# Attention scores per head in row strips of 32, and fp32 value products in column strips of 32

### Which function is being tuned?

```python
qh = q.reshape(b, s, 4, 4, 32).transpose(0, 2, 3, 1, 4)        # q = layernorm(x), 16 x 128 x 512
kh = k.reshape(b, s, 4, 32).transpose(0, 2, 1, 3)              # k = v = ctx, 16 x 128 x 128
vh = v.reshape(b, s, 4, 32).transpose(0, 2, 1, 3)
probs = softmax(einsum('bghsd,bgtd->bghst', qh, kh) / sqrt(32))
out = einsum('bghst,bgtd->bghsd', probs, vh)
out = out.transpose(0, 3, 1, 2, 4).reshape(b, s, 512) @ Wc.T + bc
x = x + tanh(g_xattn) * out
x = x + tanh(g_ffn) * ffn(layernorm(x))    # ffn: the router's 2 of 16 experts, and a shared expert
```

### What does the change do?

Each score product now takes one head: 32 rows of the queries against 32 rows of the keys, 128 columns, placed in the row strip of TensorE that holds that head (`tile_position`). Two heads of different strips alternate, and write to different banks. The keys are a dense 128 x 128 per group, in two buffers, with no zeros. A bank now holds one head index of all four groups. The value products become four fp32 products, one for each group, each into its own 32 rows of the bank and its own column strip; they wait for all four copies of the transposed probabilities. The copies of high, low and full parts become one copy per bank, and the padding of values is gone. The router writes to the projection's bank, after the attention has been added, and stands behind the last transpose.

```diff
-        probsT_high = nc.alloc_sbuf_tensor_at("probsT_high", [P, NG, D], F32R, offset=experts_at + 2 * HG * D * 4)
-        probsT_low = nc.alloc_sbuf_tensor_at("probsT_low", [P, NG, D], F32R, offset=gathered_at)
-        v_parts = nc.alloc_sbuf_tensor_at("v_parts", [P, 2, 2, NG * (P + HD)], F32R, offset=experts_at + 3 * HG * D * 4)
-
-
-        used = [3 * HG * D + 4 * NG * (P + HD)]
+        used = [2 * HG * D]
...
-        k_diag = own(NG * HG * P)
+        probsT = own(NG * D).rearrange("p (g n) -> p g n", g=NG)
+        keys = own(2 * NG * P).rearrange("p (u n) -> p u n", u=2)
...
+            def load_values(b, u):
...
-                need(sp, v_padded, b - 1)
+                need(sp, pv_done, b - 1)
...
+            def load_keys(b, u):
+
+                need(sp, scored, b * NG - NG)
                 apart(sp)
-                kd = k_diag.rearrange("p (g j t) -> p g j t", g=NG, j=HG)
+                need(sp, keys_loaded, b * (16 * HG))
+                apart(sp)
                 for j in range(HG):
-                    sp.dma_start(kd[j * HD:(j + 1) * HD, :, j, :].rearrange("p g t -> p g t"),
-                                 key_tiles[bass.ds(b, 1)].rearrange("a d (g t) -> (a d) g t", g=NG)).then_inc(keys_loaded, 16)
+                    sp.dma_start(keys[j * HD:(j + 1) * HD, u, :],
+                                 key_tiles[bass.ds(b, 1)].rearrange("a d n -> (a d) n")).then_inc(keys_loaded, 16)
...
-            def pad_values(b, u):
-
-                need(pool, ctx_loaded, b * 16 + 16)
-                need(pool, pv_done, b - 1)
-                apart(pool)
-                values = ctxs[:, u, :].rearrange("p (g d) -> p g d", g=NG)
-                padded = v_parts[:, u, :, :].rearrange("p w (g c) -> p w g c", g=NG)[:, :, :, 0:HD]
-                pool.tensor_copy(padded[:, 0], values).then_inc(v_high, 1)
-                need(pool, v_high, b + 1)
-                pool.tensor_tensor(padded[:, 1], values, padded[:, 0].bitcast(F32), ALU.subtract).then_inc(v_padded, 1)
-
-            def low_of_pT(b, g):
-                need(pool, pT_full[g], b + 1)
-                need(pool, pv_done, b)
-                pool.tensor_tensor(probsT_low[:, g, :], probsT_full, probsT_high[:, g, :].bitcast(F32),
-                                   ALU.subtract).then_inc(pT_low[g], 1)
...
-            def pv_high(b, g, u):
-                need(pe, pT_high[g], b + 1)
-                if g == 0:
-                    need(pe, v_padded, b + 1)
-                    need(pe, oT_low, b)
-                for part in range(2):
-                    pe.matmul(out_bank[:, :], v_parts[:, u, part, g * P:(g + 1) * P], probsT_high[:, g, :],
-                              start=(g == 0 and part == 0), stop=False)
-
-            def pv_low(b, g, u):
-                need(pe, pT_low[g], b + 1)
-                mm = pe.matmul(out_bank[:, :], v_parts[:, u, 0, g * P:(g + 1) * P], probsT_low[:, g, :],
-                               start=False, stop=(g == NG - 1))
-                if g == NG - 1:
-                    mm.then_inc(pv_done, 1)
+            def attend(b, u):
+                need(pe, oT_low, b)
+                need(pe, ctx_loaded, b * 16 + 16)
+                for j in range(HG):
+                    need(pe, pT_saved[j], b + 1)
+                turned = probsT.rearrange("p j (g s) -> p g j s", g=NG)
+                for g in range(NG):
+                    rows = slice(g * HD, (g + 1) * HD)
+                    mm = pe.matmul(out_bank[rows, :], ctxs[:, u, rows],
+                                   turned[:, g, :, :], start=True, stop=True, tile_position=(0, g * HD))
+                mm.then_inc(pv_done, 1)
...
-                need(pe, exped, NG * (min(i, B) if isinstance(i, int) else i) - 1)
+                need(pe, x1_done, b + 2 if not isinstance(i, int) or has(i, 2) else B)
                 need(pe, logits_saved, b)
                 for c in range(DC):
-                    mm = pe.matmul(bank[2][0:E + 1, 0:P], gates[:, c, :], xnT[:, c, bass.ds(b * P, P)],
+                    mm = pe.matmul(wc_bank[0:E + 1, 0:P], gates[:, c, :], xnT[:, c, bass.ds(b * P, P)],
                                    start=(c == 0), stop=(c == DC - 1))
                 mm.then_inc(logits_done, 1)
 
-            def scores(i, u, groups):
+            def scores(i, u, first):
                 need(pe, qT_saved, i + 1)
                 need(pe, keys_loaded, i * (16 * HG) + 16 * HG)
-                for g in groups:
-                    need(pe, exped, i * NG + g + 1 - NG)
-                    if g == 2:
-                        need(pe, logits_saved, i - LAG + 1)
-                    pe.matmul(bank[g][:, :], qT[:, u, g * P:(g + 1) * P], k_diag[:, g * D:(g + 1) * D],
-                              start=True, stop=True).then_inc(scored, 1)
+                pair = (first, first + 1)
+                for j in pair:
+                    need(pe, exped, i * HG + j + 1 - HG)
+                for g in range(NG):
+                    for j in pair:
+                        rows = slice(j * HD, (j + 1) * HD)
+                        mm = pe.matmul(bank[j][:, g * P:(g + 1) * P], qT[rows, u, g * P:(g + 1) * P],
+                                       keys[rows, u, g * P:(g + 1) * P], start=True, stop=True, tile_position=(j * HD, 0))
+                        if g == NG - 1:
+                            mm.then_inc(scored, 1)
...
-                    need(pe, pT_full[2], i - 1)
+                    need(pe, pT_saved[2], i - 1)
                     p_transpose(b, 0)
                     if has(i, 3):
                         need(pe, x2T_saved, i - 2)
                     else:
                         need(pe, qT_saved, i + 1)
                     p_transpose(b, 1)
+                if has(i, 1):
+                    need(pe, pT_saved[0], b + 1)
+                    p_transpose(b, 2)
+                if has(i, 0):
+                    scores(i, u, 0)
+                if has(i, 1):
+                    need(pe, pT_saved[1], b + 1)
+                    p_transpose(b, 3)
                 if has(i, 3):
                     if isinstance(i, int) and i == 3:
                         pe.wait_ge(loaded, 16 * 5)
                     router(i - 3, i)
                 if has(i, 1):
-                    pv_high(i - 1, 0, v)
-                    pv_low(i - 1, 0, v)
-                if has(i, 0):
-                    scores(i, u, (0,))
-                if has(i, 1):
-                    p_transpose(b, 2)
-                if has(i, 0):
-                    scores(i, u, (1,))
-                if has(i, 1):
-                    need(pe, pT_full[1], b + 1)
-                    p_transpose(b, 3)
-                if has(i, 0):
-                    scores(i, u, (2,))
-                if has(i, 1):
-                    pv_high(b, 1, v)
-                    pv_low(b, 1, v)
-                    pv_high(b, 2, v)
-                    pv_high(b, 3, v)
-                    pv_low(b, 2, v)
-                    pv_low(b, 3, v)
+                    attend(b, v)
...
-                nc.scalar.activation(probsT_high[:, g, :], turn[1 - g % 2][:, :], ACT.Copy).then_inc(pT_high[g], 1)
-                if g in (1, 2):
-                    need(act, pT_low[3 - g], b if g == 1 else b + 1)
-                    nc.scalar.activation(probsT_full, turn[1 - g % 2][:, :], ACT.Copy).then_inc(pT_full[g], 1)
+                nc.scalar.activation(probsT[:, g, :], turn[1 - g % 2][:, :], ACT.Copy).then_inc(pT_saved[g], 1)
...
-                    save_pT(i - 2, 2)
...
-                need(dve, pT_high[g], b + 1)
-                need(dve, pv_done, b)
-                nc.vector.tensor_tensor(probsT_low[:, g, :], turn[1 - g % 2][:, :], probsT_high[:, g, :].bitcast(F32),
-                                        ALU.subtract).then_inc(pT_low[g], 1)
+                nc.vector.tensor_copy(probsT[:, g, :], turn[1 - g % 2][:, :]).then_inc(pT_saved[g], 1)
...
-                if has(i, 2):
-                    low_of_pT(i - 2, 3)
...
-                    low_of_pT(i - 1, 0)
...
+                if has(i, 2):
+                    mean_x1(i - 2)
+                    scale_x1(i - 2)
+                if has(i, 1):
+                    save_pT(i - 1, 2)
                 if has(i, 3):
                     need(dve, logits_done, i - 2)
                     nc.vector.tensor_copy(logitsT[0:E + 1, bass.ds((i - 3) * P, P)],
-                                          bank[2][0:E + 1, 0:P]).then_inc(logits_saved, 1)
-                if has(i, 2):
-                    mean_x1(i - 2)
-                    scale_x1(i - 2)
+                                          wc_bank[0:E + 1, 0:P]).then_inc(logits_saved, 1)
```

More of the change, by code:

```diff
@@ L154, in flamingo_block @@
         xn = tile_hot_f32[:, 0:2 * D].rearrange("p (u n) -> p u n", u=2)
-        probsT_full = tile_hot_f32[:, 2 * D:3 * D]
         token_f = own(NT)
@@ L196, in flamingo_block @@
         keys_loaded = sem("keys_loaded")
-        v_high, v_padded = sem("v_high"), sem("v_padded")
```

(44 more changed lines are left out.)

### What did one profiled run look like?

One profiled execution on the slowest core, in us unless ns is written; L12 is line 12 of the kernel. 1 busy time (PEld: TensorE's weight loads), 2 busy tenths in 40 slices (PEclk: granted clock), 3 DMA queues, 4 the chain that ended last, 5 costly groups with the idle time before them and its releaser, 6 DMA issues.

```text
span 544.1 us, 9463 instructions
## 1 busy us (share of the span) xinstructions
PE 518.8 (95%) x2314; PEld 358.9 (66%) x2315; DVE 310.7 (57%) x704; ACT 232.0 (43%) x781; POOL 244.3 (45%) x317
## 2 busy tenths in 40 slices
PE   1899999999999999889999999999999999999997
PEld 0366777777777776444456666666666658888885
DVE  5577777777777777379233333333333367884723
ACT  4667777777777776130012222222222253211310
POOL 2768777767777776200323323333333007771000
PEclk9899999999999999999999999999999999999999
DMA  6214612222222210186735555455555327782202
GB/s 167 67 45 145 216 63 63 63 63 64 70 69 69 81 40 20 39 334 284 287 139 156 155 151 151 140 147 147 154 151 154 117 79 211 230 265 67 77 0 77
DMA packets 35431, 68.22 MB, mean 125 GB/s; under 512 B 5520, under 2 KB 15760, under 8 KB 35152
## 3 DMA queue, kind: packets, MB, share of 16 engines
q1 hardware_dynamic: 29088, 47.23, 24.7%
q0 software_dynamic: 6320, 20.71, 14.5%
HBM read 47.22 MB, written 20.71 MB: 125 GB/s over the span
## 4 chain that ended last, share of the span: by engine, by line
PE 91%; DVE 2%; POOL 1%; SPq 1%; issue 1%; DMA 1%; ACT 0%; DVEq 0%; POOLq 0%
PE bank L685 17%; PE bank L712 17%; PE bank L463 11%; PE bank L538 10%; PE bank L700 7%; PE bank L510 6%; PE bank L480 5%; PE bank L596 3%; PE bank L515 3%; PE bank L527 3%; PE bank L485 3%; PE bank L603 3%; PE bank L612 3%; PE bank L678 2%; DMA xs<-x 1%
## 5 line engine op out<-in xcount | busy, mean ns | idle before, releaser
L685 PE MATMUL bank<-experts,shared 128*128 x376 | 93.3, 391 | 1.6 <-ACT shared L843 1.0
L777 ACT ACTIVATE experts<-bank,experts 128x128 f32<-128x128 f32 x256 | 90.2, 382 | 4.1 <-DVE experts L916 4.1
L374 POOL TENSOR_TENSOR experts<-experts 128x512 f32<-128x512 f32 x64 | 66.0, 1042 | 51.8 <-DVE experts L922 51.8
L685 PEld LDWEIGHTS bank<-experts,shared 128*128 128x128 f32 x376 | 67.6, 189 | 19.0 <-issue 11.6
L538 PE MATMUL bank<-experts 128*128 128x512 f32 x128 | 68.9, 625 | 5.4 <-DMA experts<-keys_t 4.9
L463 PEld LDWEIGHTS bank<-ident,experts 128*128 128x128 f32 x384 | 47.4, 142 | 33.4 <-issue 18.6
L463 PE MATMUL bank<-ident,experts 128*128 128x128 f32 x384 | 56.1, 276 | 8.4 <-POOL experts L406 6.5
L440 POOL DMA_INDIRECT gathered<-xn_dram,tokens_now x47 | 46.3, 985 | 38.5 <-POOL tokens_now L437 38.5
L839 ACT ACTIVATE silu_c<-bank 128x128 f32<-128x128 f32 x47 | 13.0, 278 | 114.5 <-PE bank L685 114.5
L712 PE MATMUL bank<-x_parts,ws_parts 128*128 128x512 f32 x264 | 61.7, 391 | 0.0
L777 ACT ACTIVATION_READ_ACCUMULATOR experts<-bank,experts 128x1 f32 x256 | 57.0, 222 | 0.0
(11 more groups left out here) (142 smaller groups left out, 819.9 us busy)
## 6 DMA issues: line engine op xcount, KB each, us to landing
y_dram<-shared SPq DMA_DIRECT2D x47, 256.0 KB
xs<-x SPq DMA_DIRECT2D x16, 256.0 KB, 2.7
experts<-keys_t SPq DMA_DIRECT2D x64, 64.0 KB, 2.2
xn_dram<-experts SPq DMA_DIRECT2D x16, 256.0 KB, 2.2
experts<-w_t SPq DMA_DIRECT2D x1, 4096.0 KB, 13.3
out<-xs SPq DMA_DIRECT2D x16, 256.0 KB, 2.8
experts<-ctx SPq DMA_DIRECT2D x16, 64.0 KB, 2.3
ws_down<-wc_t SPq DMA_DIRECT2D x1, 1024.0 KB, 6.5
```

The costliest lines, as they stand in the source:

```text
L374: pool.tensor_tensor(p4, p4, s4, ALU.mult).then_inc(normed, 1)
L685: mm = pe.matmul(bank[4 + v][:, 0:2 * I], xgT[:, v, c * P:(c + 1) * P], w13[:, bass.ds(e_up * DC + c, 1), :], start=(c == 0), stop=(c == D ...
L777: last = nc.scalar.activation(probs[:, h * P:(h + 1) * P], bank[g][:, j * P:(j + 1) * P], ACT.Exp, bias=neg_max[:, h:h + 1], accum_out=row ...
```

### What were the times without the change?

| | |
|---|---|
| measured time | 547.68 us |
| span of the profiled execution | 544.1 us |
| TensorE matmul busy, whole span | 518.8 us (95%) |
| L538 scores (x128 records, two for each of 64 products) | 68.9 us |
| L463 all transposes (x384) | 56.1 us |
| L510 value products, high probabilities (x128) | 45.4 us |
| L777 exponentials, ACT (x256; 4 make a group) | 90.2 us, 382 ns each |
| L374 division by the sums, POOL (x64) | 66.0 us, 1042 ns each |
| L390 low parts, POOL (x32) | 41.0 us, 1282 ns each |
| L916 maxima, DVE (x64) | 43.5 us, 683 ns each |
| L789 high parts of the probabilities, ACT (x48) | 28.9 us, 603 ns each |

### What happened to the run time?

Change in run time: +7.1%.

The changed kernel takes 585.61 us, the median of 4 runs (583.02 to 586.69), beside 547.16 us for the kernel before in the same comparison: a ratio of 1.0708 (95% interval 1.0671 to 1.0746). It is 38 us slower, where 21 us faster was forecast.

What follows compares the result with a forecast made beforehand. The order of TensorE's work was taken to set the 12.76 us step until another chain holds it at 11.4; 1.35 us less over 15.5 steps gives 21 us, so 527 us, range 513 to 543.

Steps and rivals of the forecast that it cites:

- TensorE sets the step before the change, and the score products get shorter in strips: Attention pipeline: TensorE, busy all 30 us of a stretch, sets the step; scores fall from 3.45 to 2.2 us, saving 1.2.
- The value products take 2.15 us: Attention step: four fp32 value products fill five slots of 0.43 us, 2.15 against 2.75, saving 0.6 us.
- TensorE's work comes to about 10.9 us a step: Attention step of 12.76 us: after the score and value savings TensorE has about 10.9 us of work.
- A chain of other engines lies close and holds the step at 11.4 us: Attention loop from router through maxima, tokens, scores, exponentials, division and back: near 10.7 us by durations, some 11.4 with handovers.
- Full clock throughout: Attention pipeline: TensorE busy at full clock for 30 us; new score records priced at 0.11 us, value slots at 0.43.
- The strongest way to the other side: In attention, scores stay 3.45 us or more, values cost 0.7 more; step 13.5, about 560 us; slower overall 0.12.
- The zeroing ahead of the first batch gives 1 us: Ahead of the first batch, the zeroing gives perhaps 1 us more, counted as within the range.

### Why was the prediction wrong?

The main cause, with its number: the change took about 2.5 us of TensorE's work out of each of the attention's steps, but its new order of work put two waits of 1.1 to 1.6 us on TensorE in every step, and behind them TensorE ran for part of nearly every step at the lower of its two clocks (2.0 us a step). An average step went from 12.75 to 15.42 us. With nothing but two copies on VectorE put at other places, the changed kernel went from 585.6 to 531.3 us, faster than the 544.9 of the kernel before in that comparison.

- *TensorE sets the step before the change, and the score products get shorter in strips.* Right. Scores were forecast at 2.2 us a step and take 2 x 1.09, where they took 3.45 before.
- *The value products take 2.15 us, since a strip's second record waits for its first.* Mis-sized, to the good side: eight records of 0.43 us (two a product) span about 1.0 us, so all four strips run at once. Against it, a group of four transposes next to products in strips takes 0.58 us instead of 0.43, three times a step. The page "TensorEngine Tiling (Array Packing)" of the Trainium skill says under Tiling Modes (Key Properties) that tiles work independently and that changing the mode drains TensorE; the 1.0 us agrees with the first, and the 0.15 us more of a group of transposes fits the second, which no run here tests by itself. The Trainium skill's "TensorE: Matmul & The Clock Gate", Part 3, has 2.38 times for three column tiles; here four give 8 x 0.43 / 1.0, about 3.4 times.
- *TensorE's work comes to about 10.9 us a step.* It is nearer to 10.2: 12.76, less 3.0 for the products, plus 0.45 for the transposes. With both copies on VectorE moved, most steps take 11.26 us of which 1.12 are a wait, which leaves 10.1.
- *A chain of other engines lies close and holds the step at 11.4 us.* This is the step that failed. The chain was followed from the router over the maxima, the tokens and the scores to the exponentials and back, and the projection was left beside it. But TensorE and VectorE each work in a fixed order. The projection waits for VectorE's copy of the attention, the copy stands behind the maximum of the scores of head 2 of every group, and those scores now come one step later, behind the tokens' transpose (before, only the last of four score products stood there, and its maximum came after the copy); that transpose waits for two maxima behind the copy of the logits, which waits for the router at the end of the step. So TensorE's own work lies on the loop together with two round trips to VectorE. A step of 15.90 us is then 10.4 us of work, 3.2 of waits (1.21, 1.54 and 0.42) and 2.3 of the half clock; over 12 steps the waits are 3.2 us on average too. With both copies on VectorE moved, a step took 11.54 us on average. That lies close to the forecast 11.4, but there too TensorE waits 1.1 us a step, for a division on GpSimd that stands behind an addition by order; that the forecast chain holds this step was not shown, so the closeness is no support for it.
- *Full clock throughout.* All new products were priced at the full clock of the profile before; that failed with the waits. Granted 1.00 while TensorE was never idle, it went to 0.50 inside a step where TensorE waited 1.54 us, worked 1.76 and waited 1.54. The projection and what follows up to the next transposes took 5.6 us there (5.2 on average) instead of 3.3 in the kernel with both copies moved. With the waits filled by ten products a step that nothing reads, the clock stayed at 1.00 and the kernel took 559.1 us: more work and some 25 us less time (ratios of 1.0261 and 1.0708 to the kernel before), and a step of 13.42 us on average instead of 15.42. "TensorE: Matmul & The Clock Gate" in the Trainium skill, Part 1, says that the gate goes by how busy TensorE has recently been; the filled kernel agrees.
- *The strongest way to the other side was strips that do not run at once.* It did not come: they run at once. The wait of the values for all four copies, which it also named, was hidden by the router in the changed kernel; other waits decided.
- *The zeroing ahead of the first batch gives 1 us.* The first scores start 0.7 us earlier (11.76 against 12.50), but the first projection 3.7 us later (35.73 against 32.07), since the first steps have more waits and run slowly for longer: up to 39.3 us the products take about twice as long as later (a group of 16 score records 2.08 us, then 1.16), although the profile gives the granted clock there as 1.00.

Which part of the change made which wait: with the router back in its old place and bank the wait before the tokens' transpose fell from 1.1 to 1.6 us to 0.24 or less and the kernel took 558.9 us. With the copy of the attention alone moved ahead of the late maximum it took 554.4 us, with the copy of the logits alone moved back 568.8. The gains against 585.6 (31 and 17 us) add up to 48; together they gave 54 (by the ratios 5.4 and 3.0 points alone, 9.6 together). The waits alone do not add up to more: they fell by 1.3 and 0.9 us a step alone, 2.0 together. The rest is the clock: the projection and what follows it took 5.2 us a step in the changed kernel, 4.6 and 5.1 with one copy moved, and 3.3 with both. That the scores of head 2 come a step late was not undone by itself; that it feeds the second wait is read from the trace.

### What carries over to other kernels?

When work is cut from the engine that is full, write down the loop of the new step with each engine's own fixed order in it, above all where an operation stands behind another only by order (a copy behind a maximum, a maximum behind a copy of logits). Cutting work also exposes waits that were hidden under it, and on TensorE a wait is paid a second time through the clock: look at the granted clock beside the busy share. Before such a change is given up, move the operation that others wait for only because of the order; here two moves on VectorE turned 7.1% slower into 2.5% faster.

### What was not expected of the hardware?

- Waits of 1.1 to 1.6 us, one or two in a step of 13 to 16 us, went with a fall of TensorE from 2.4 to 1.2 GHz for 3 to 6 us of nearly every step (in the changed kernel granted 0.50 from 91.90 to 97.09, 1.00 again from 98.90; the fall came in 11 of 12 steps, and with only the wait before the tokens' transpose left, in 10 of 12). With one wait of 1.1 us a step, in the kernel with both copies moved, it came in 2 of 12. Filling the waits of the changed kernel with products keeps the clock at 1.00 throughout.
- Four fp32 products of 512 columns in four column strips, written one after another, ran at once: eight records of 0.43 us in about 1.0 us, the second record of a product too.
